# A routed feed-forward kernel: weight loads moved ahead of the row stores, the low halves moved to VectorE, and the row weights of mixed tiles moved to GpSimd

**Profiler page.** One profiled execution on the slowest core, in us unless ns is written; L12 is line 12 of the kernel. 1 busy time (PEld: TensorE's weight loads), 2 busy tenths in 40 slices (PEclk: granted clock), 3 DMA queues, 4 the chain that ended last, 5 costly groups with the idle time before them and its releaser, 6 DMA issues.

```text
span 365.7 us, 6667 instructions
## 1 busy us (share of the span) xinstructions
PE 285.2 (78%) x1729; PEld 243.6 (67%) x1729; DVE 218.2 (60%) x751; ACT 142.6 (39%) x419; POOL 217.5 (59%) x248
## 2 busy tenths in 40 slices
PE   3999820420899999999999999999999999993000
PEld 1555420310577777789999999999999999992000
DVE  1167888960467777765555555555565555551695
ACT  0647657500243423324444444444444444441000
POOL 3009999443068778647777777777767777753000
PEclk9999975555699999999999999999999999998555
DMA  6996884098112324335333333333323333321998
GB/s 246 444 362 185 261 291 172 30 256 196 44 47 67 122 82 124 91 128 158 113 110 120 103 113 112 113 117 107 120 89 111 119 108 117 114 93 48 373 414 355
DMA packets 20930, 58.27 MB, mean 159 GB/s; under 512 B 4928, under 2 KB 9792, under 8 KB 20672
## 3 DMA queue, kind: packets, MB, share of 16 engines
q1 hardware_dynamic: 12496, 33.95, 27.0%
q0 software_dynamic: 7680, 23.60, 20.7%
q10 hardware_dynamic: 720, 0.30, 0.3%
HBM read 41.98 MB, written 15.86 MB: 158 GB/s over the span
## 4 chain that ended last, share of the span: by engine, by line
PE 67%; DVE 13%; DMA 11%; issue 4%; SPq 2%; ACT 2%; DVEq 0%; POOLq 0%; ACTq 0%
PE bank L1082 14%; PE bank L1101 11%; PE bank L1136 8%; PE bank L1138 8%; DMA w_large_down<-large_down 5%; PE bank L1058 5%; DMA y_back<-y_rows 4%; PE bank L1091 4%; PE bank L1116 3%; PE bank L963 3%; PE bank L1118 2%; PE bank L1132 2%; PE bank L951 2%; SPq L355 2%; PE bank L971 1%
## 5 line engine op out<-in xcount | busy, mean ns | idle before, releaser
L417 POOL DMA_INDIRECT y_rows<-y_sb,scatter_index x80 | 81.3, 1016 | 59.8 <-ACT y_sb L566 33.5
L410 POOL DMA_INDIRECT h_tile<-h_rows,gather_table x80 | 78.0, 975 | 32.7 <-issue 16.5
L537 ACT ACTIVATE tileT_high<-tileT 128x256 fp32r<-128x256 f32 x80 | 33.3, 416 | 119.1 <-DVE tileT L868 119.1
L1082 PE MATMUL bank<-w_high,tileT_high 128*128 (+1 forms) x160 | 72.4, 453 | 0.0
L1101 PE MATMUL bank<-w_large_up,tileT 128*128 x256 | 62.6, 326 | 0.0
L860 DVE TENSOR_TENSOR tileT_low<-tileT,tileT_high 128x256 fp32r<-128x256 f32 x80 | 39.2, 490 | 38.7 <-ACT tileT_high L537 38.7
L917 DVE COPY hiddenT<-bank 96x128 f32<-96x128 f32 (+1 forms) x80 | 25.1, 314 | 51.5 <-PE bank L1118 51.5
L405 POOL TENSOR_SCALAR row_hot<-iota_half,slot_row,token_value 128x128 f16<-128x128 f16 x48 | 39.2, 829 | 24.7 <-DVE slot_row L732 24.6
L1101 PEld LDWEIGHTS bank<-w_large_up,tileT 128*128 128x128 f32 x256 | 43.4, 190 | 3.5
L1082 PE MATMUL bank<-w_low,tileT_high 128*128 (+1 forms) x160 | 45.2, 283 | 0.0
L1058 PE MATMUL bank<-identity,h_tile 128*128 128x128 f32 x160 | 31.1, 277 | 16.8 <-DMA w_large_down<-large_down 16.2
(11 more groups left out here) (170 smaller groups left out, 497.4 us busy)
## 6 DMA issues: line engine op xcount, KB each, us to landing
y_back<-y_rows SPq DMA_DIRECT2D x16, 512.0 KB, 9.9
w_large_up<-large_up SPq DMA_DIRECT2D x16, 384.0 KB, 5.4
w_small_up<-small_up SPq DMA_DIRECT2D x1, 4096.0 KB, 14.8
w_large_down<-large_down SPq DMA_DIRECT2D x1, 3072.0 KB, 18.1
h_rows<-h_sb SPq DMA_DIRECT2D x16, 160.0 KB, 1.9
xT<-x_blocks SPq DMA_DIRECT2D x4, 512.0 KB, 6.7
w_small_down<-small_down SPq DMA_DIRECT2D x16, 128.0 KB, 5.2
x_back<-x_rows SPq DMA_DIRECT2D x4, 512.0 KB, 3.9
```

Source lines behind the costliest of these rows:

```text
L410: pool.indirect_dma_start(h_tile[:, t % H_RING, :], None, h_dram[:, :], bass.IndirectOffsetOnAxis(gather_table[:, t:t + 1].bitcast(U32), 0))\
L417: pool.indirect_dma_start(y_dram[:, :], bass.IndirectOffsetOnAxis(scatter_index[:, j:j + 1].bitcast(U32), 0), y_sb[:, j, :], None).then_in ...
L537: nc.scalar.activation(tileT_high[:, t % 2, :, :], tileT[:, t % 2, :, :], ACT.Copy)\
L1082: last = pe.matmul(out, rows[:, j, part, :], rhs(w, part), start=t < MIXED and c == 0 and n == 0, stop=c == KC - 1 and n == len(small) - 1 ...
```

**Timings so far.**

- median of 3 runs: 368.75 us (367.81 to 369.45)
- the profiled execution: 367.87 us, span 365.7 us
- PE busy: 285.2 us, 78%
- DVE busy: 218.2 us, 60%
- ACT busy: 142.6 us, 39%
- POOL busy: 217.5 us, 59%
- DMA: 58.27 MB, mean 159 GB/s
- granted TensorE clock, 40 to 60 us / 60 to 80 us / 80 to 100 us: 0.74 / 0.50 / 0.57
- PE busy in 100 to 140 us / 140 to 335 us: 38.4 of 40 us / 191.7 of 195 us

**Computes.**

```python
# x: 16 blocks x 128 rows x 256; itok: one adapter of 8 for each block
h  = x @ W.T + scal[a] * ((x @ A[a].T) @ Bm[a].T)      # rank 16, a = itok[block]
logits = h @ gate_w.T                                  # 32 experts
rw     = softmax(logits)
_, sel = top_k(sigmoid(logits), 4)
w      = rw[sel] / sum(rw[sel])
cw_large[t, sel] += w                                  # 32 experts of width 96
cw_small[t, sel // 2] += w                             # 16 chunks of width 128
moe(h, Wg, Wu, Wd, cw) = sum_e (silu(h @ Wg[e]) * (h @ Wu[e]) * cw[:, e]) @ Wd[e]
out = x + moe(h, Wg, Wu, Wd, cw_large) + 0.05 * moe(h, cWg, cWu, cWd, cw_small)
```

**Change tried.**

1. On SyncE's queue all weights are issued behind x, before the first h store: the small up, the small down (one transfer instead of 16), and the large up and down in four parts each. Before, pieces of the large up and the small down were issued group by group between the h stores, and the large down after the last store.
2. VectorE makes all 16 low halves: four before the tiles and one behind each of the first twelve tiles.
3. The row weights and scatter indices of mixed tiles are made by GpSimd, two tiles ahead, in rings of four.
4. TensorE makes the four logits of a group before it transposes the group's rows.
5. VectorE multiplies the probabilities with the choice, and scans the ranks, before it places the group (`pick`), and not in `weigh`.

```diff
--- before.py
+++ after.py
@@ -55,7 +55,7 @@
     TILES = MIXED + PURE
 
     SPLIT_FIRST = CHUNKS * 5 // 8
-    VECTOR_LOWS = 4
+    LOWS_BEFORE = 4
 
     POOL_HOTS = TOP_K - 1
 
@@ -69,10 +69,10 @@
     KEY_STEP, SLOT_STEP = 1 << 15, 1 << 14
 
     FILLER, TAKEN = -1.0, -2.0
-    BLOCK_EXPERTS, BLOCK_CHUNKS = EXPERTS // BLOCKS, CHUNKS // BLOCKS
+    WEIGHT_PARTS = 4
 
     ROUTE_STEPS = 8
-    WEIGH_STEPS = 3
+    WEIGH_STEPS = 2
     PLACE_STEPS = 5
     assert KEY_STEP * (EXPERTS + 2) < 1 << 24 and EXPERTS == 2 * CHUNKS and TILES <= P and CINTER == P and TILES * P <= SLOT_STEP
 
@@ -198,8 +198,8 @@
         expert_table = sb("expert_table", [1, PURE], I32)
         rows_of = sb("rows_of", [P, CHUNKS, 2])
         index_of = sb("index_of", [P, CHUNKS, 2])
-        mixed_weight = sb("mixed_weight", [P, 2, 3])
-        mixed_index = sb("mixed_index", [P, 2, 2])
+        mixed_weight = sb("mixed_weight", [P, UNROLL, 3])
+        mixed_index = sb("mixed_index", [P, UNROLL, 2])
         scatter_index = sb("scatter_index", [P, UNROLL], I32)
         gather_table = sb("gather_table", [P, TILES], I32)
 
@@ -225,13 +225,12 @@
         adapter_scales_ready = sem("adapter_scales_ready")
         masks_ready = sem("masks_ready")
         mixed_step = sem("mixed_step")
-        mixed_indexed = sem("mixed_indexed")
+        mixed_weighed = sem("mixed_weighed")
         squared = sem("squared")
         weights_loaded = sem("weights_loaded")
         small_down_loaded = sem("small_down_loaded")
         small_up_loaded = sem("small_up_loaded")
         w_high_made = sem("w_high_made")
-        low_by_pool = sem("low_by_pool")
         low_by_vector = sem("low_by_vector")
         spare_rows_made = sem("spare_rows_made")
         spare_rows_stored = sem("spare_rows_stored")
@@ -316,29 +315,18 @@
                 rows = h_dram[TOKENS + v * P:TOKENS + (v + 1) * P, :]
                 sp.dma_start(rows[:, 0:D + EXPERTS], spare_zeros[:, :]).then_inc(spare_rows_stored, 16)
                 sp.dma_start(rows[:, D + EXPERTS:], spare_index[:, v, :]).then_inc(spare_rows_stored, 16)
-
-
             sp.dma_start(w_small_up[:, :, :, :], small_up).then_inc(small_up_loaded, 16)
-
-            def store_h(b):
+            sp.dma_start(w_small_down[:, :, :], small_down).then_inc(small_down_loaded, 16)
+            for n in range(WEIGHT_PARTS):
+                e = slice(n * EXPERTS // WEIGHT_PARTS, (n + 1) * EXPERTS // WEIGHT_PARTS)
+                sp.dma_start(w_large_up[:, e], large_up[:, e]).then_inc(weights_loaded, 16)
+                sp.dma_start(w_large_down[:, e], large_down[:, e]).then_inc(weights_loaded, 16)
+
+            for b in range(BLOCKS):
                 sp.wait_ge(rows_copied, b + 1)
                 sp.wait_ge(weights_put, 2 * (b // UNROLL + 1))
                 sp.dma_start(h_dram[b * P:(b + 1) * P, :], h_sb[:, b % H_RING, :]).then_inc(h_stored[b // UNROLL], 16)
 
-            def load_weights(b):
-
-                e = bass.ds(b * BLOCK_EXPERTS, BLOCK_EXPERTS)
-                sp.dma_start(w_large_up[:, e], large_up[:, e]).then_inc(weights_loaded, 16)
-                c = bass.ds(b * BLOCK_CHUNKS, BLOCK_CHUNKS)
-                sp.dma_start(w_small_down[:, c], small_down[:, c]).then_inc(small_down_loaded, 16)
-
-            for g in range(GROUPS):
-                for j in range(UNROLL):
-                    load_weights(g * UNROLL + j)
-                for j in range(UNROLL):
-                    store_h(g * UNROLL + j)
-
-            sp.dma_start(w_large_down[:, :, :], large_down).then_inc(weights_loaded, 16)
 
             for n in range(PIECES):
                 sp.wait_ge(tileT_ready, (n + 2) * UNROLL)
@@ -419,10 +407,21 @@
                     y_sb[:, j, :], None).then_inc(scattered[j], 16)
 
 
-            def make_low(c):
-                pool.wait_ge(w_high_made, c + 1)
-                pool.tensor_tensor(w_low[:, c], w_small_up[:, c], w_high[:, c].bitcast(F32), ALU.subtract)\
-                    .then_inc(low_by_pool, 1)
+            def weigh_mixed(t):
+                j, row = t % UNROLL, h_tile[:, t % H_RING, :]
+                pool.wait_ge(gathered[t % H_RING], 16 * (t // H_RING + 1))
+                if t >= UNROLL:
+
+                    pool.wait_ge(hidden_ready, t - UNROLL + 1)
+                    pool.wait_ge(scattered[j], 16 * (t // UNROLL))
+                pool.tensor_tensor(mixed_weight[:, j, 0:2], row[:, D + 2 * t:D + 2 * t + 2], rows_of[:, t, :], ALU.mult)
+                index = D + EXPERTS + 2 * t
+                pool.tensor_tensor(mixed_index[:, j, :], row[:, index:index + 2], index_of[:, t, :], ALU.mult)\
+                    .then_inc(mixed_step, 1)
+                pool.wait_ge(mixed_step, t + 1)
+                pool.tensor_scalar(scatter_index[:, j:j + 1], mixed_index[:, j, 0:1], mixed_index[:, j, 1:2], None, ALU.add)
+                pool.tensor_tensor(mixed_weight[:, j, 2:3], mixed_weight[:, j, 0:1], mixed_weight[:, j, 1:2], ALU.add)\
+                    .then_inc(mixed_weighed, 1)
 
             pool.wait_ge(tables_written, 1)
             for g in range(GROUPS):
@@ -430,9 +429,10 @@
             pool.wait_ge(spare_rows_stored, 16 * 2 * UNROLL)
             for t in range(H_AHEAD):
                 gather(t)
+            pool.wait_ge(masks_ready, 1)
+            weigh_mixed(0)
+            weigh_mixed(1)
             for t in range(TILES):
-                if VECTOR_LOWS + t < CHUNKS:
-                    make_low(VECTOR_LOWS + t)
                 if t + H_AHEAD < TILES:
                     n = t + H_AHEAD
                     if n >= H_RING:
@@ -440,8 +440,10 @@
                         pool.wait_ge(down_copied, n - H_RING + 1)
                     gather(n)
 
+                if t + 2 < MIXED:
+                    weigh_mixed(t + 2)
                 if t < MIXED:
-                    pool.wait_ge(mixed_indexed, t + 1)
+                    pool.wait_ge(mixed_weighed, t + 1)
                 else:
                     pool.wait_ge(index_copied, t - MIXED + 1)
                 pool.wait_ge(down_copied, t + 1)
@@ -510,7 +512,7 @@
             make_row_hots(GROUPS - 1)
 
 
-            act.wait_ge(small_down_loaded, 16 * BLOCKS)
+            act.wait_ge(small_down_loaded, 16)
             nc.scalar.activation(w_small_down[:, :, :], w_small_down[:, :, :], ACT.Copy, scale=SMALL_SCALE)\
                 .then_inc(small_down_scaled, 1)
 
@@ -673,6 +675,14 @@
                                   chosen_sum[:, :, UNROLL - 1], ALU.add).then_inc(chosen_ready, 1)
                 assert done[0] == ROUTE_STEPS
 
+            def pick(g):
+
+                dve.wait_ge(probs_ready, g + 1)
+                dve.tensor_tensor(picked[:, :, :], probs[:, :, :], chosen_rows[:, :, :], ALU.mult)\
+                    .then_inc(probs_read, 1)
+                dve.tensor_tensor_scan(flat(rank[:, :, :]), flat(reset_e[:, :, :]), flat(chosen_rows[:, :, :]),
+                                       0.0, ALU.mult, ALU.add).then_inc(rank_step, 1)
+
             def weigh(g):
 
                 done = [0]
@@ -683,17 +693,12 @@
                     ins.then_inc(weigh_step, 1)
                     dve.wait_ge(weigh_step, g * WEIGH_STEPS + done[0])
 
-                dve.wait_ge(probs_ready, g + 1)
-                link(dve.tensor_tensor(picked[:, :, :], probs[:, :, :], chosen_rows[:, :, :], ALU.mult))
-                dve.sem_inc(probs_read, 1)
+                dve.wait_ge(probs_read, g + 1)
                 link(dve.tensor_reduce(sums[:, 1, :], picked[:, :, :], axis=AX_X, op=ALU.add))
                 link(dve.reciprocal(sums[:, 2, :], sums[:, 1, :]))
                 if g >= 2:
                     dve.wait_ge(h_stored[g - 2], 16 * UNROLL)
                 half = g % 2 * UNROLL
-                ins = dve.tensor_tensor_scan(flat(rank[:, :, :]), flat(reset_e[:, :, :]), flat(chosen_rows[:, :, :]),
-                                             0.0, ALU.mult, ALU.add)
-                ins.then_inc(rank_step, 1)
                 dve.wait_ge(rank_step, g + 1)
                 dve.scalar_tensor_tensor(h_sb[:, half:half + UNROLL, D + EXPERTS:ROW], rank[:, :, :], float(TOKENS),
                                          over_e(row_base[:, g * UNROLL:(g + 1) * UNROLL]), ALU.mult, ALU.add)\
@@ -750,6 +755,7 @@
                                            base_offset[:, :], ALU.mult, ALU.add))
             for g in range(GROUPS):
                 route(g)
+                pick(g)
                 place(g)
                 if g + 1 < GROUPS:
                     weigh(g)
@@ -852,7 +858,7 @@
                 .then_inc(tables_written, 1)
 
 
-            for c in range(VECTOR_LOWS):
+            for c in range(LOWS_BEFORE):
                 make_low(c)
 
             def split_low(t):
@@ -868,27 +874,10 @@
                 dve.tensor_copy(tileT[:, t % 2, :, :], tile_bank[:, 0:D].rearrange("p (c t) -> p c t", c=KC))\
                     .then_inc(tileT_copied, 1)
 
-            def weigh_mixed(t):
```

(54 more changed lines are left out.)

**Effect.** New time over old: 1.018, so slower.

The changed kernel took 376.17 us (median of 4 runs, 374.99 to 381.15) against 369.1 us before (367.81 to 369.66): a ratio of 1.018, interval 1.015 to 1.022. It is slower by 7.1 us by these medians. In the profiled executions the span went from 365.7 to 373.2 us.

The account below looks back on a forecast made before the run. Routing was taken as a chain through VectorE, the tile part as bound by TensorE. 368.75 us, plus 8.5 for a later first tile, minus 3.5 for mixed tiles, gave about 373.8 us, range 366.5 to 380.

Parts of the forecast that it names:

- The step on what can be won: TensorE's wait for the down weights, 73.61 to 91.69 us: loading weights earlier wins at most some 12 us.
- The step on when the weights end: SyncE's queue: weights end at about 53 us, group 0's stores land at about 55.5, third group's reciprocal 17 us later.
- The step on the low clock: Routing part: TensorE, idle before, does group 3's dense product probably at the low clock, an estimated 4 us more.
- The step on the early pick: Routing part, before the gather table: picking early gives back 0.6 us.
- The step on the mixed tiles: Tile part: mixed tiles go from 4.17 towards 3.85 us; twelve or thirteen at 0.3 us less give back 3.5 us.
- The step on the queue that serves in order: SyncE's queue serves in order: 128 KB pieces took 15.5 us behind a 4 MB load; stores wait behind 15.7 MB.
- The other side: Stores land by 50 us, TensorE's clock stays high, table only 12 us later: 365.3 us; faster by over 0.5% had chance 0.16.

**Why the forecast of a loss was right.**

**The main cause.** All weights were issued in front of the first h store, and the stores of the first group then landed at 59.8 us, 28.7 us after their issue. The ring of h rows has places for two groups, so ScalarE could not copy the rows of group 2 before that; it waited 21.9 us, and TensorE and VectorE with it. The gather table moved from 76.2 to 98.3 us and the first tile from 91.78 to 102.81 us. With the old order of the queue, and the rest of the change kept, the kernel took 362.8 us instead of 376.2; with only the new order the kernel before took 384.5 instead of 368.8. With the large weights moved behind the stores of the second group alone it took 355.9 us: stores of the third group still took 24 to 26 us to land there, but ScalarE never waited for one. So it isn't the loads, nor late stores as such. It is that the stores of the first group, which free the ring's places for the third, came late. (Those of the second group had landed by 61.4 us in the changed kernel, before anyone asked for their places.)

**The step on what can be won: right.** The prediction said that loading the weights earlier could bring the first tile forward by some 12 us at most, to 80 us. With the large weights behind the second group's stores it came to 82.68 us, 9.1 us earlier than in the kernel before. The missing 2.7 us are the last group's stores, which land at 78.4 us and hold up the gathers.

**The step on when the weights end: right in kind, mis-sized.** The forecast had the weights end at about 53 us and the first group's stores land at about 55.5, from a rate of 390 GB/s. The weights ended at 58.3 us and the stores landed at 59.80: in 40 to 60 us the DMA engines were at a share of 1.00 and moved 310 GB/s. The forecast allowed that the down weights were "perhaps a little slower"; their quarters came at 240 GB/s, against some 365 for those of the up weights. The late landing is 4.3 us of the 21.5 us by which the third group's reciprocal came later (62.34 us against 40.87); the forecast said 17.

**The step on the low clock: right in kind, too large.** TensorE stood still in 40 to 60 us, with the granted clock at 0.52 in that stretch, that is about the level of 1.2 GHz. The dense product of group 3 then took 5.1 us instead of 3.5, at a granted clock of 0.69 (1.00 again in 66.6 to 69 us). But a part of that lay beside VectorE's own chain: from the third to the fourth reciprocal it took 11.33 us instead of 9.67, 1.7 us more, where 4 had been estimated.

**The step on the early pick: small, as said.** The change multiplies the probabilities with the choice, and scans the ranks, before it places a group and not after. From the fourth reciprocal to the table it took 24.6 us instead of 25.7, 1.0 us less (0.6 forecast). Putting the logits ahead of the transposes of the rows wasn't given a price. With only the new queue order it took 4.1 us from the store's landing to the third reciprocal; in the changed kernel, with the logits first, 2.5 us. In the kernel before, where no store was waited for, it had no such wait to shorten.

The front part thus lost 11.0 us where 8.5 were forecast: the table was 22.1 us later, not 20, and from the table to the first tile it took 4.3 us, not 3.6. That the total came out within 2.4 us of the 376.2 measured is partly luck: the stores were 4.3 us later than forecast and the low clock cost 2.3 us less.

**The step on the mixed tiles: right in size, and the reason is now shown.** The forecast gave back 3.5 us; the tile part became 3.8 us shorter, the mixed tiles going from 4.17 to 3.85 us, the pace at which only TensorE limits. It named the low halves and the small row-weight operations together. With only the low halves moved to VectorE the kernel took 364.7 us instead of 368.8, and the tile part was 4.0 us shorter: the low halves are all of it, as far as tile parts can be told apart (with the old queue order and the rest of the change it was 238.2 us, 0.6 us less again). While GpSimd made them (1.29 us each), VectorE's subtraction for the low half of a tile took up to 1.18 us and ended 0.3 us behind GpSimd's in all eleven cases where the two met; without them it took 0.43 us each time. VectorE's extra 0.68 us for each tile fitted in its idle time. The Trainium skill, "SBUF — State Buffer", section "Who interferes with whom", says that a VectorE instruction with two inputs in SBUF contends with a GpSimd instruction that reads SBUF; both instructions here are of those kinds, and the trace agrees (up to 1.18 against 0.43 us).

**The step on the queue that serves in order: right for one queue, but not the whole of it.** The forecast read the order from small loads that took 15.5 us behind a large one. That suggests that a second queue would free the stores. With the stores issued on ScalarE's queue the last store of the first group still took 22.8 us, and the kernel 371.9 us. With the weights cut into 16 parts instead of 4 besides, it took 10.6 us and the kernel 358.4 us. On SyncE's queue, then, the stores wait for the weights in front of them (28.2 to 28.7 us, all four together). On a queue of their own they take turns with them in the same DMA engines, about one weight packet for each store packet: they landed 4.3 us apart beside packets of 8.8 KB and 1.6 us apart beside packets of 2.3 KB.

**The other side did not come about.** It needed stores that land by 50 us and a high clock. They landed at 59.8 us with the clock low.

**What to carry to other kernels.**

Before a load is moved ahead of a store, ask what waits for the store to land: a store that frees a place in a ring lies on the critical path although nobody reads its data yet. Put such stores first, and large loads behind the last of them; here that was worth 20 us, from an order on one queue (355.9 us against 376.2, and against 368.8 before). Where loads and such stores must overlap, a queue of its own for the stores is little help alone (371.9 us), and with the loads in small pieces much more (358.4 us). And elementwise work with two inputs in SBUF on GpSimd can be paid for on VectorE: look at whether the same VectorE instruction is longer while GpSimd works.

**What the hardware showed that was not expected.**

- A queue of its own does not let small transfers past large ones. Four stores of 160 KB in 1.1 KB packets took up to 22.8 us beside weight packets of 8.8 KB on another queue, and 10.6 us beside packets of 2.3 KB. In the kernel before, such a store landed in 1.8 to 2.3 us.
- Full DMA engines do not always move the same. With a share of 1.00 in 40 to 60 us they moved 310 GB/s, and 358 GB/s with a share of 0.99 in 20 to 40 us. The slower loads are those into 96 partitions: 240 GB/s against some 365 in the changed kernel. In the kernel with the large loads behind the second group's stores it was 280 against 320 GB/s, so the ratio is not fixed. Whether the 96 partitions or the shorter runs of a row (8 KB against 12 KB) make them slower was not tried.
- A VectorE subtraction that met one of GpSimd's did not slow down in proportion. It ended 0.3 us after GpSimd's, having started 0.4 or 1.0 us behind it.
